# A second slot for the projection weights in a fused attention and expert kernel

### Which function is being tuned?

```python
# layer: attention over three neighbours, then a mixture of 8 experts
xp = x @ Wp.T + bp
q = ((xp @ Wq.T + bq) * scale).reshape(b, s, H, DH)
k = (xp @ Wk.T + bk).reshape(b, s, H, DH)
v = (xp @ Wv.T + bv).reshape(b, s, H, DH)
idx = jnp.stack([(i - 1) % s, i, (i + 1) % s], axis=1)
scores = jnp.einsum('bshd,bsnhd->bshn', q, k[:, idx])
attn = jax.nn.softmax(scores, axis=-1)
out = jnp.einsum('bshn,bsnhd->bshd', attn, v[:, idx]).reshape(b, s, d)
x = layernorm(x + out @ Wo.T + bo)
# top 2 of 8 experts, each relu(x W1)^2 W2, D = W = 1024, weighted sum
x = layernorm(x + ffn(x, router_w, w1, w2))
```

### Which lines change?

`wxt` becomes twice as large, and the loads of the three matrices alternate between its halves. The wait of GpSimd for TensorE at the end of each of the first two blocks goes. In its place only the load of the third matrix waits, for the end of the first block. Two further edits put a condition on NTT, which is 2 here, so they change nothing in this program.

```diff
-    wxt = psb("wxt_sb", [128, NCH * 1024], BF16)
+    wxt = psb("wxt_sb", [128, 2 * NCH * 1024], BF16)
...
+    proj_done = {}
     for xi, (wxt_h, c_sb, cb_sb, scale) in enumerate(
             [(wqt, cqt, cbq, 0.125), (wkt, ckt, cbk, 1.0), (wvt, cvt, cbv, 1.0)]):
+        par0 = (xi % 2) * NCH * 1024
         ldb()
-        v_wx = dma("gpsimd", wxt.rearrange("p (c n) -> p c n", n=1024),
+        if xi >= 2:
+            p.wait("gpsimd", s_pe, proj_done[xi - 2])
+        v_wx = dma("gpsimd",
+                   wxt[:, par0: par0 + NCH * 1024].rearrange("p (c n) -> p c n", n=1024),
                    wxt_h.rearrange("(c p) n -> p c n", p=128), s_ld, writes=[_h(wxt)])
...
-                    rhs = wxt[:, kc * 1024 + jg * 512: kc * 1024 + jg * 512 + 512]
+                    rhs = wxt[:, par0 + kc * 1024 + jg * 512: par0 + kc * 1024 + jg * 512 + 512]
...
-                lhs = wxt[:, kc * 1024 + jc * 128: kc * 1024 + jc * 128 + 128]
+                lhs = wxt[:, par0 + kc * 1024 + jc * 128: par0 + kc * 1024 + jc * 128 + 128]
...
-        if xi < 2:
-            p.wait("gpsimd", s_pe, s_pe.n)
+        proj_done[xi] = s_pe.n
...
-                if Hh == NPASS - 1 and e == E - 1 and tt == NTT - 1:
+                if Hh == NPASS - 1 and e == E - 1 and tt == NTT - 1 and NTT >= 2:
...
-        if Hh == NPASS - 1:
+        if Hh == NPASS - 1 and NTT >= 2:
```

### What did one profiled run look like?

One profiled execution on the slowest core, in us unless ns is written; L12 is line 12 of the kernel. 1 busy time (PEld: TensorE's weight loads), 2 busy tenths in 40 slices (PEclk: granted clock), 3 DMA queues, 4 the chain that ended last, 5 costly groups with the idle time before them and its releaser, 6 DMA issues.

```text
span 3336.3 us, 43502 instructions; the slowest of 8 cores (3297.1 to 3336.3 us)
## 1 busy us (share of the span) xinstructions
PE 2789.1 (84%) x13600; PEld 1289.5 (39%) x13600; DVE 1450.8 (43%) x2666; ACT 866.1 (26%) x1507; POOL 89.4 (3%) x127
## 2 busy tenths in 40 slices
PE   3578778878886479989988889997898997899994
PEld 1245345534542134434433334432343442344441
DVE  0001534353335444445556445545444555555555
ACT  1134345444533221111122111123111112211113
POOL 1000000000000000000000000000000000000000
PEclk9789788988887689989988999998999998899996
DMA  3410100110100262433432523523443353234421
GB/s 53 71 25 14 26 7 20 26 17 13 23 20 4 56 118 51 76 58 69 76 70 81 103 51 56 97 51 76 101 81 67 56 91 75 72 68 78 75 51 51
DMA packets 98764, 189.71 MB, mean 57 GB/s; under 512 B 3256, under 2 KB 11448, under 8 KB 98544
## 3 DMA queue, kind: packets, MB, share of 16 engines
q0 software_dynamic: 77744, 153.38, 26.8%
q1 hardware_dynamic: 20800, 33.56, 3.1%
HBM read 315.05 MB, written 25.17 MB: 102 GB/s over the span
## 4 chain that ended last, share of the span: by engine, by line
PE 73%; DMA 9%; DVE 6%; issue 4%; ACT 3%; DVEq 2%; ACTq 1%; POOLq 0%; POOL 0%; SPq 0%
PE ps_h L1068 26%; PE ps_y L894 23%; PE ps_mm L401 10%; DMA w1e<-w 5%; PE ps_mm L551 3%; PE ps_f L225 3%; DVEq L49 2%; DMA xbt<-xs 2%; PE ps_s L445 2%; ACTq L49 1%; ACT wbe L503 1%; DVE otok L1017 1%; DVE ln2t L1005 1%; PE ps_b L945 1%; PE ps_b L937 1%
## 5 line engine op out<-in xcount | busy, mean ns | idle before, releaser
L1068 PE MATMUL ps_h<-r1n_ps,w1e 128*128 128x512 bf16 x4096 | 923.0, 387 | 44.5 <-DMA w1e<-w 35.1
L894 PE MATMUL ps_y<-a_sb,w2e 128*128 128x512 bf16 x4096 | 909.2, 383 | 31.1 <-DVE y_acc L903 31.1
L1075 ACT ACTIVATE t1u<-ps_h 128x512 bf16<-128x512 f32 x512 | 305.6, 597 | 1427.4 <-PE ps_h L1068 1379.7
L1068 PEld LDWEIGHTS ps_h<-r1n_ps,w1e 128*128 128x128 bf16 x4096 | 401.7, 99 | 551.9 <-issue 101.3
L894 PEld LDWEIGHTS ps_y<-a_sb,w2e 128*128 128x128 bf16 x4096 | 402.6, 99 | 528.0 <-issue 56.7
L906 DVE TENSOR_TENSOR y_acc<-y_acc,ps_y 128x512 f32<-128x512 f32 x448 | 307.9, 687 | 393.6 <-PE ps_y L894 390.7
L1080 DVE TENSOR_TENSOR t1u<-t1u,ps_gb 128x512 bf16<-128x512 bf16 x256 | 176.0, 688 | 246.0 <-ACT t1u L1075 241.4
L1080 DVE TENSOR_TENSOR t1u<-t1u,ps_b 128x512 bf16<-128x512 bf16 x256 | 176.0, 688 | 178.4 <-ACT t1u L1075 176.6
L1084 DVE TENSOR_TENSOR a_sb<-t1u 128x512 bf16<-128x512 bf16 x512 | 217.7, 425 | 48.2 <-issue 1.4
L551 PE MATMUL ps_mm<-k_sb,wot_sb 128*128 128x512 bf16 x512 | 140.7, 442 | 30.5 <-DVE pscr L522 24.2
L225 PE MATMUL ps_f<-wxt_sb,wp_sb 128*128 128x512 bf16 x384 | 90.6, 401 | 79.7 <-DMA wxt_sb<-wqt 46.1
(11 more groups left out here) (153 smaller groups left out, 1695.4 us busy)
## 6 DMA issues: line engine op xcount, KB each, us to landing
w1e<-w POOLq DMA_DIRECT2D x32, 2048.0 KB, 13.2
w2e<-w POOLq DMA_DIRECT2D x32, 2048.0 KB, 13.4
out<-otok SPq DMA_DIRECT2D x8, 2048.0 KB, 7.2
xbt<-xs POOLq DMA_DIRECT2D x32, 256.0 KB, 3.8
r1n_hbm<-r1n_stg SPq DMA_DIRECT2D x8, 1024.0 KB, 5.1
r1n_ps<-r1n_hbm SPq DMA_DIRECT2D x4, 2048.0 KB, 17.8
wp_sb<-wp POOLq DMA_DIRECT2D x1, 2048.0 KB, 16.3
wxt_sb<-wqt POOLq DMA_DIRECT2D x1, 2048.0 KB, 16.1
```

What stands on the lines that cost most here:

```text
L894: En.matmul(o[:], l, r, start=a, stop=b),
L1068: En.matmul(o[:], l, r, start=a, stop=b),
L1075: va = p.do("scalar", lambda En, o=t1, i_=role.t: En.activation(o, i_[:], AF.Relu), reads=[_h(role.t)], writes=[_h(t1u)], inc=s_act)
```

### How fast was the old version?

| what | value |
|---|---|
| timed runs | 3332.57 and 3509.41 us |
| the profiled execution's own time | 3337.81 us |
| its span (slowest core, core 1) | 3336.3 us |
| spans of the eight cores | 3297.1 to 3336.3 us |
| mean granted TensorE clock, core 1 | 0.893 |
| TensorE (PE) busy | 2789.1 us, 84% |
| VectorE (DVE) busy | 1450.8 us, 43% |
| ScalarE (ACT) busy | 866.1 us, 26% |
| GpSimd (POOL) busy | 89.4 us, 3% |
| chain that ended last, by engine | PE 73%, DMA 9%, DVE 6%, issue 4% |
| the fold's matmuls of 512 columns (L225) | 90.6 us busy, 79.7 us idle before them |

### What happened to the run time?

Run time went down by 0.88%.

The kernel became about 0.9% faster: the ratio of its times to those of the kernel before is 0.9912, with a 95% interval of 0.9893 to 0.9931. The medians are 3340.97 us before and 3306.27 us after. The profiled execution took 3297.66 us, with a span of 3296.1 us on core 3, the slowest.

A forecast was written before the change was run, and what follows sets the result against it. The prediction took TensorE's waits for two matrix transfers in the first 192 us as what the change removes: 3337.8 - 33.6 = 3304 us. It predicted 3303 us, between 3285 and 3325.

The forecast's parts named there:

- The sum of 33.55 us: First 192 us, TensorE: waits before the second and third block go whole, 16.95 + 16.60 us; the wait for wqt stays.
- The new wait on GpSimd costs nothing: Projection loads: wvt, held until the first block ends, lands near 100.5 us, before the second block ends near 122.
- TensorE beside a running load is no slower: Projection blocks: no slowdown beside loads; the third block, beside the load of wot, took 29.20 us against 30.70.
- Nothing counted for the clock: Projection blocks: no gain counted; clock falls to 0.50 while sparse bias matmuls still run, so each block goes on starting cold.
- A lower clock in the later stages: Long expert stage: lost idle rest lowers the clock; 1.5% more of 2789 us TensorE work, 42 us, gives 3346 us.

### Why was the prediction right?

**The cause.** The kernel became faster because TensorE no longer stands idle for two transfers of projection weights in the fold. Before, the second and third block of matmuls waited 17.0 and 16.6 us on the slowest core; after, neither waits. With the second buffer kept and only the old waits put back, the ratio to the kernel before was 1.0013 (0.9979 to 1.0047), where the changed kernel has 0.9912: the gain hangs on the waits. The Trainium skill advises in "Trainium Kernel Development and Optimization", section Best Practices, to double-buffer so that transfers overlap compute; the trace agrees, as the load of wvt ran from 86.07 to 103.4 us beside a busy TensorE.

**The sum of 33.55 us.** The prediction added up the two waits of the slowest core, 16.95 + 16.60 us, and the sum held. On the mean of eight cores the fold ended at 160.62 us instead of 194.57 us, 33.95 us sooner. Two small things lie inside that figure: the two waits were 34.6 us long on the mean of eight cores, about 1 us more than on the slowest one, and the three blocks became 0.56 us longer in sum. The slowest core's time gives the ratio 0.9912, about 29 us, with an interval from 23 to 36 us (0.0069 and 0.0107 of 3336 us), which holds 33.55. The forecast was 3303 us and the median 3306.27 us. Why the slowest core's time gives some 4 us less than the fold is not shown. The mean of the eight cores' spans fell by 33.0 us (3316.3 to 3283.3 us, from two series), by 18.0 us with only the first wait removed, for 16.9 us in the fold, and by 35.0 us with both removed by three slots, for 34.1 us.

**The new wait on GpSimd costs nothing.** The load of the third matrix now waits on GpSimd until the first block has ended, for 36.19 us in the trace. With a third slot and no such wait the fold ended at 160.43 us, 0.19 us from the changed kernel, and the bias stretches, behind which a late load would hold TensorE up, summed to 23.06 us against 23.11 us.

**TensorE beside a running load is no slower.** The statement is right, but the reading that the prediction took it from does not show it. It compared two blocks of the kernel before, the third beside the load of wot with 29.20 us and the second with 30.70 us. These windows of core 1 before (length, busy PE PEld DVE ACT POOL with counts, granted clock, DMA share, GB/s) show where the 1.5 us come from:

```profile
100.70:104.00 3.30, 3.29 (x8) 1.14 (x9) 0.00 (x0) 0.00 (x0) 0.00 (x0) 0.50 0.00 0
104.00:108.00 4.00, 4.00 (x14) 1.54 (x13) 0.00 (x0) 0.94 (x2) 0.00 (x0) 0.67 0.02 4
...
155.00:157.00 2.00, 2.00 (x5) 0.66 (x6) 0.00 (x0) 0.00 (x0) 0.87 (x1) 0.50 0.16 6
157.00:158.00 1.00, 1.00 (x4) 0.40 (x3) 0.00 (x0) 0.00 (x0) 0.00 (x0) 0.58 0.78 68
158.00:160.00 2.00, 2.00 (x11) 0.88 (x9) 0.00 (x0) 0.60 (x1) 0.00 (x0) 1.00 1.03 180
```

By the shares 0.67 and 0.58 the clock came back some 5.9 us after the second block began and some 2.9 us after the third: 3 us less at half clock make the block 1.5 us shorter, and the load has no part in it. The clean comparison is at full clock throughout, in the kernel with the bias matmuls moved behind all three blocks. There stretches of 8 us at a granted clock of 1.00 held 39 matmuls each with a DMA share of 0.65, of 0.97 and of 0.01. In the changed kernel the second block, beside the loads of wvt and wot, took 30.37 us; the third began after the last of them had landed (120.2 us) and took 30.51 us.

**Nothing counted for the clock.** The prediction said that each block would go on starting at the lower clock, because the clock falls while the sparse bias matmuls still run. So it was: the clock falls at about 83.7 us while they run (three windows of one microsecond read 1.00, 0.85 and 0.50 for 82 to 85 us), and the second and third block began at 0.50, as they had before. The blocks together changed by 0.56 us. With the bias matmuls moved behind all three blocks the clock stayed at 1.00 and the blocks took 4.9 us less than in the changed kernel on the mean of eight cores, which shows what keeps them cold. The Trainium skill states in "TensorE: Matmul & The Clock Gate", section What's actually happening, that the throttled state is the default and that activity releases it. The rows agree as far as they go: the clock fell in the sparse stretch and rose again only within the next dense block, there between 88 and 92 us, where a window reads 0.68.

**A lower clock in the later stages did not come.** The prediction's strongest way to a slower kernel was that the idle time in the fold had rested TensorE and that the long expert stage would pay for its loss, 42 us, for 3346 us. The granted clock, averaged over the span of each core, was 0.893 to 0.902 before and 0.901 to 0.905 after, no lower. With only the first of the waits removed the time fell by 18.3 us for 16.9 us saved in the fold, so nothing was taken back there either.

### What carries over to other kernels?

A wait that a transfer ends, on the engine that sets the end, is worth its own length when the transfer can be issued early enough; here two waits of 17 us gave 34 us in the fold, and removing one gave 17 us. Check whether each load lands before it is wanted: with that slack (103 against 122 us here) a third buffer adds nothing. Where many loads share one semaphore, take the wait from the engine's own timeline, since the chain may run through loads that nobody waited for. Before two blocks are compared to price one thing, check that both ran at the same clock: here 1.5 us between two equal blocks came from the clock alone.

### What did the runs show of the hardware?

TensorE's clock can fall while TensorE still works. Groups of eight one-column matmuls, 0.34 us of work and one group every 0.97 us, ran when the clock went from 1.00 to 0.50, with no longer pause ahead of the fall than the 0.63 us between two groups. On the eight cores of the changed kernel the second and third block then took 29.8 to 30.4 us from the first matmul to the first bias matmul, where 27.6 us (128 x 0.216 us, the pace measured with the bias matmuls moved last) is an estimate of the length at full clock.

In all eleven executions that the ratio of the changed kernel rests on, the cores fall into pairs (0 and 1, 2 and 3, and so on) of which one ends 25 to 33 us after the other. The profiled one has 3292.5 and 3266.1 us on cores 0 and 1, and 3266.8 and 3296.1 us on cores 2 and 3. Which of the two is late changes from run to run. The lines of groups of core 1, an early one, and then of core 3, a late one, of the profiled execution of the changed kernel (out and in, count, busy us, mean ns, idle us before and its releasers) show part of it, the wait for the experts' first weights:

```profile
L1072 PE MATMUL ps_h<-r1n_ps,w1e 128*128 128x512 bf16 x4096 | 918.0, 385 | 25.8 <-DMA w1e<-w 16.0 <-ACT t1u L1079 9.9
```

```profile
L1072 PE MATMUL ps_h<-r1n_ps,w1e 128*128 128x512 bf16 x4096 | 926.0, 388 | 41.7 <-DMA w1e<-w 34.4 <-ACT t1u L1079 7.0
```

The late core waits 18.4 us longer for w1e. In the kernel before, core 1 was the late one and waited 35.1 us, and core 3 waited 14.5 us, so the change neither made nor mended it. What the cores of a pair share was not tested. It matters for reading times: the time of the slowest core moved between 3297.66 and 3316.03 us in the changed kernel, while the mean fold end of the eight cores differed by 0.19 us between the changed kernel and the one with a third slot.
